# Respacing twelve late matrix units and loading the first expert inputs earlier in an attention and experts kernel

## What was changed

The places of the twelve late units change. With them move the helpers of DVE and POOL around chunk 0, and the queue of loads fetches the inputs of chunks 0 and 1 at (13, 24) in place of (14, 4). The loads of the experts' weights, and of `w_bound` and `head_sb`, which the two GRAM units wait for (`bound_loaded`), are issued where they were, at (11, 5), behind the loads of group 12.

```diff
-LATE_AT = ((12, 3), (12, 5), (12, 27), (14, 14), (14, 27), (14, 29), (15, 4), (15, 9), (15, 12), (15, 20), (15, 22),
-           (15, 29))
+LATE_AT = ((11, 26), (12, 4), (12, 24), (13, 28), (14, 7), (14, 18), (15, 4), (15, 8), (15, 11), (15, 16), (15, 22),
+           (15, 32))
 GRAM_Q, GRAM_K, LIMITS, ROUTE, P0A, P0B, T0, ROUTED0, BACK0, P1A, P1B, T1 = range(len(LATE_AT))
...
-                if at == 4 and g == GROUPS - 2:
+                if at == 24 and g == GROUPS - 3:
                     sp.wait_ge(weights.low_ready, 1)
...
+                if i == GROUPS - 3:
+                    if at == 26:
+                        opens.prepare_pool(pool)
+                    if at == 32:
+                        opens.att_lows(pool, 0, 0)
                 if i == GROUPS - 2:
-                    if at == 11:
-                        opens.prepare_pool(pool)
-                    if at == 13:
-                        opens.att_lows(pool, 0, 0)
-                    if at == 14:
+                    if at == 3:
                         opens.x_and_bias(pool, 0, 0, 0)
-                    if at == 32:
+                    if at == 26:
                         opens.roots(pool, 0)
...
-                if first and at == 11:
+                if i == GROUPS - 3 and at == 26:
                     opens.prepare_dve(dve)
-                if first and at == 12:
+                if i == GROUPS - 3 and at == 30:
                     opens.att_highs(dve, 0, 0)
-                if first and at == 30:
+                if first and at == 20:
                     opens.statistics(dve, 0, 0, unit_read, LATER * UNITS + P0B + 1)
                     opens.norm(dve, 0, 0, 3)
-                if second and at == 0:
+                if first and at == 28:
                     for stage in (4, 5):
                         opens.norm(dve, 0, 0, stage)
```

## The computation

```python
# x: (4, 2048, 256); 16 heads of 16; 8 experts of width 128
q, k = _rope(xn @ Wq.T), _rope(xn @ Wk.T)          # xn = layernorm(x), by heads
attn = softmax(q k^T / 16 + causal mask)
x = x + (attn @ v) @ Wo.T + bo
xn = layernorm(x)
gates = top2_softmax(cos(xn, centroids) + xn @ w_route.T)
x = x + sum_e gates[e] * (gelu(xn @ w1[e] + b1[e]) @ w2[e] + b2[e])
```

## Baseline

| | before |
|---|---|
| median of the runs | 1644.94 us |
| profiled execution, own time | 1644.18 us |
| its span | 1642.4 us |
| PE busy, share of the span | 1585.9 us, 97% |
| ACT busy | 1309.0 us, 80% |
| POOL busy | 799.1 us, 49% |
| DVE busy | 760.9 us, 46% |
| L921, exponentials of the scores: busy, idle before them | 1009.2 us, 87.5 us |

### One profiled run, no edit

The page is one execution under the profiler, slowest core; times in us unless marked ns, Lnnn a source line. Parts: engine busy times, 40 slices in busy tenths (PEclk is TensorE's granted clock), DMA queues, the critical chain, the costliest instruction groups (busy, mean ns, idle before and its releaser), DMA issues. The chain is left out here.

```text
span 1642.4 us, 32034 instructions
## 1 busy us (share of the span) xinstructions
PE 1585.9 (97%) x11815; PEld 856.4 (52%) x11815; DVE 760.9 (46%) x1788; ACT 1309.0 (80%) x1543; POOL 799.1 (49%) x644
## 2 busy tenths in 40 slices
PE   6899999999999999999999999999999999999998
PEld 5543433343333333333433333333588888888887
DVE  7532432334233333333211313133388787887887
ACT  6589999899898999989899999998755555465563
POOL 4653545446445464444542432435455655555552
PEclk9899999999999999999999999999999999999999
DMA  6996574746647366572847726610111212112100
GB/s 234 295 198 169 116 126 130 138 98 113 131 139 136 88 122 124 144 112 91 135 101 165 110 37 136 90 33 8 58 40 46 69 38 75 40 38 77 38 24 31
DMA packets 82749, 167.97 MB, mean 102 GB/s; under 512 B 10588, under 2 KB 39428, under 8 KB 74948
## 3 DMA queue, kind: packets, MB, share of 16 engines
q1 hardware_dynamic: 82628, 166.35, 45.1%
HBM read 99.20 MB, written 67.11 MB: 101 GB/s over the span
## 5 line engine op out<-in xcount | busy, mean ns | idle before, releaser
L921 ACT ACTIVATE b_probs<-bank 128x1024 f32<-128x1024 f32 x1088 | 1009.2, 1116 | 87.5 <-PE bank L744 85.0
L1001 POOL TENSOR_TENSOR b_probs<-b_probs,b_tri 128x512 f32<-128x512 f32 (+1 forms) x320 | 340.6, 1079 | 560.3 <-ACT b_probs L921 560.2
L764 PE MATMUL bank<-b_probs,b_v 128*32 128x512 f32 (+3 forms) x5120 | 582.8, 541 | 14.3 <-POOL b_probs L1001 10.5
L744 PE MATMUL bank<-b_q,b_k 48*128 48x512 f32 (+3 forms) x2560 | 434.7, 420 | 11.0 <-DMA b_v<-v_dram 6.9
L744 PEld LDWEIGHTS bank<-b_q,b_k 48*128 48x128 f32 x2560 | 204.4, 185 | 401.6 <-ACT b_probs L921 246.4
L1894 POOL TENSOR_TENSOR c_hid<-c_hid,c_hid 128x512 fp32r<-128x512 f32 x128 | 165.4, 1293 | 184.0 <-ACT c_hid L1858 183.4
L1855 ACT ACTIVATE c_hid<-bank,c_b 128x512 f32<-128x512 f32 x128 | 88.3, 690 | 187.8 <-PE bank L1740 184.9
L1936 DVE SCALAR_TENSOR_TENSOR c_acc<-bank,c_gates,c_acc 128x256 f32<-128x256 f32 x448 | 191.7, 474 | 68.4 <-PE bank L1773 68.0
L764 PEld LDWEIGHTS bank<-b_probs,b_v 128*32 128x32 f32 x5120 | 110.7, 108 | 203.7 <-issue 149.6
L1251 DVE STREAM_TRANSPOSE b_o<-bank 128x512 f32<-128x512 f32 x64 | 45.9, 717 | 353.5 <-PE bank L764 353.5
L1773 PE MATMUL bank<-c_w,c_hid 128*128 128x256 f32 x1536 | 209.5, 285 | 0.1
(11 more groups left out here) (140 smaller groups left out, 1153.1 us busy)
## 6 DMA issues: line engine op xcount, KB each, us to landing
parts_dram<-a_parts SPq DMA_DIRECT2D x64, 512.0 KB, 7.9
b_q<-parts_dram SPq DMA_DIRECT2D x90, 256.0 KB, 8.6
b_k<-parts_dram SPq DMA_DIRECT2D x90, 256.0 KB, 18.8
v_dram<-a_v SPq DMA_DIRECT2D x16, 1024.0 KB, 5.0
b_v<-v_dram SPq DMA_DIRECT2D x15, 1024.0 KB, 24.8
a_x<-x SPq DMA_DIRECT2D x16, 512.0 KB, 3.9
att_dram<-b_on SPq DMA_DIRECT2D x256, 32.0 KB, 1.7
c_att_sb<-att_dram SPq DMA_DIRECT2D x16, 512.0 KB, 4.5
```

The lines of the kernel that those rows point to most:

```text
L744: mm = pe.matmul(scores_slot(m)[:, side, part.columns], k_sb[g % 2][of, pair, part.keys], q_sb[g % 2][of, pair, part.tokens], start=True, ...
L764: mm = pe.matmul(bank[2 * HD * j:2 * HD * (j + 1), 6 + half[chunk], part.queries], v_heads[g % 2][:, part.kb, j, :], probs[(2 * n + j // 2 ...
L921: nc.scalar.activation(probs[m % PB][:], scores_slot(m), ACT.Exp, scale=1.0 / HD).then_inc(probs_ready, 1)
L1001: nc.gpsimd.tensor_tensor(of, of, tri_sb[:].unsqueeze(2).to_broadcast([P, 2, len(steps[n].masked), P]), ALU.mult).then_inc(probs_masked, 1)
```

## A guess before measuring

The prediction took the exponentials on ACT to set the pace in the late groups, running dry when PE makes no scores. Its terms, 1644.9 + 7.5 + 2 + 1, gave about 1655 us; it predicted 1654.5, between 1650 and 1658.5.

## Measured

The edit cost 0.71% of the run time.

| | before | after |
|---|---|---|
| median of the runs | 1644.96 us | 1656.92 us |
| ratio, 95% interval | | 1.0071, 1.0059 to 1.0084 |
| profiled execution, own time; its span | 1644.18; 1642.4 us | 1656.58; 1654.8 us |
| PE busy | 1585.9 us, 97% | 1588.4 us, 96% |
| ACT busy | 1309.0 us, 80% | 1309.2 us, 79% |

What grew is the time in which the exponentials wait for scores: 11.3 us more in the page's row of L921.

What follows compares the result with a forecast made beforehand.

Steps and rivals of the forecast that it cites:

- +7.5 us on that wait: At (11, 26), PE stands still for `head_sb` from about 886.8 to 894.3 us and ACT runs dry: +7.5 us.
- The low clock behind the wait: PE's rows after GRAM_Q's wait for `head_sb` run slower, as at the lower clock: +2 us.
- BACK0, the unit that turns the routing scores of chunk 0 back for DVE, one step earlier: One step earlier, BACK0 meets DVE in the normalisation of a finished chunk: +1 us, an estimate.
- Spacing: Late groups: each unit pays for its ring slot however far its neighbour is, so spreading units saves little: 0 us.
- the forecast's way to 1641 us: At GRAM_Q the load is in time; spacing pairs saves about 4 us: 1641 us; faster by over 0.2% given 0.04.

## Review

### Why the prediction was right, and which of its terms were off

The change made the kernel 12.0 us slower (1644.96 to 1656.92 us); the forecast was 1654.5, between 1650 and 1658.5. Its terms add up to 1655.4; why the forecast stands a little lower it doesn't say.

- **Main cause: the first unit, GRAM_Q, was put eleven steps ahead, in front of its data.** The forecast read from the trace before that PE would come to the place near 886.8 us and that the mask it waits for lands at 894.3, and put +7.5 us on that wait. After the change PE came there at 888.2, waited 8.29 us for that transfer, and ACT, which sets the pace of attention, stood idle for 11.79 us where the unit had cost 1.55. With this unit alone put six steps later in the changed kernel, PE did not wait and the kernel took 1646.52 us, 10.4 us less. With this unit alone moved in the kernel before, the same wait came (8.35 us, ACT idle for 12.04) and the kernel took 1651.74 against 1644.58 us, 7.2 us more.
- **The low clock behind the wait** was put at 2 us, an estimate from the 1.5 us behind the wait of 2.02 us in the earlier trace rows; the granted clock there was 0.50 from 1148.60 to 1151.61 us, so those rows were read rightly. After the change the granted clock was 1.00 from 887.17 to 888.20 us, ahead of the wait, and 0.50 from 896.53 to 900.20, behind it; the unit took 3.75 us where it takes 1.99, so 1.8 us. That a longer wait brings a little more was the author's estimate, and the traces show no such order: PE's rows next behind the wait took 1.9 us more in all after 8.29 us (the change), 2.4 after 8.35 (GRAM_Q alone moved) and 4.4 after 6.36 (the loads first).
- **BACK0, the unit that turns the routing scores of chunk 0 back for DVE, one step earlier** was put at 1 us, and this term was mis-sized: it cost 3.0 us of ACT's time in the trace. The reading was right that DVE would still be normalising a finished chunk, as it was before. But that work did not move and PE came to it about a step earlier, a step being near 1.8 us, so PE's wait for DVE grew from 0.30 to 2.27 us, and the granted clock fell to 0.52 behind it (1132.5 to 1134.5 us). With GRAM_Q already later, putting BACK0 back by one step took the kernel from 1646.52 to 1642.25 us, 4.3 us, the low clock after the wait included.
- **Spacing was put at 0**, as a unit was to pay for its slot however far its neighbour is; this term was off the other way. The four units that project chunks 0 and 1 (P0A, P0B, P1A, P1B) stood in two pairs before; spread out they cost ACT 3.73 us in place of 4.77. With both bad places mended, the new order took 1642.25 us against 1644.58, which is 0.999 of it (0.998 to 0.9999). So spacing and the earlier inputs together win about 2 us, just outside the error of the measurement; how that divides between them was not tried.
- **What the forecast did not see**: a second hold at the same place. With the mask and the matrix loaded ahead of the experts' weights, so that GRAM_Q started on time, the kernel took 1658.26 us, no better (four executions, 1651.51 to 1660.07). DVE, which has to free the unit's slot of the ring, was itself waiting until 896.3 us for a store of 32 KB pieces, issued from 890.20 us on, behind the weights in the same queue, and PE waited 6.36 us for the slot. In the changed kernel that wait, until 897.2 us, is hidden behind PE's own. So the wait for the mask was read rightly, but it was not the only bar to this place, and the forecast's way to 1641 us, with the load there in time, would not have opened by the load alone.

The two terms that were off, +1 for BACK0 and 0 for spacing, partly cancel in the trace (+2.0 and -1.0 us against the forecast), and that is luck. The traced execution after the change also lost 1.4 us ahead of the place and won 1.5 us at a wait for masks near the end, where the clock stayed full (1.00 from 1161.19 to 1165.00 us); neither is put down to the change.

### What to carry to other kernels

When work is moved earlier in a list that runs in order, look up when the last of its inputs lands and when the engine that must free its buffer gets there; here both came eight to ten us too late for the new place, and with the first alone mended no gain showed. When a unit moves by a step past work that doesn't move, count the whole step as a wait; here a step near 1.8 us added 1.97 us of it. A burst of loads on one queue also delayed the small stores behind it here: they were issued 24 us after their data were ready, and DVE waited 7.46 us for them. In a place that fits, spacing units in a ring of three slots saved 0.2 to 0.4 us for each unit of a pair: worth taking, but small beside the wait at GRAM_Q, for which ACT stood 11.79 us.

### What the runs showed of the hardware

A wait of about 2 us did not always cost PE its clock. Near the end of attention PE waited 2.00 to 2.02 us for masks in all six traces. In four of them value products that take 1.06 to 1.07 us at the full clock took 1.93 to 1.94 behind it, at a granted clock of 0.50; in two, that of the change and that with GRAM_Q alone moved, none did, at 1.00. After 2.24 us for DVE, with GRAM_Q later, the next score product took 1.21 us in place of 0.73, at 0.50. The three longer waits around GRAM_Q, of 6.36, 8.29 and 8.35 us, were all followed by rows at a granted clock of 0.50. So equal waits near 2 us differed in price by 1 to 2 us of ACT's time from one execution to the next.

DVE's product of 128x256 took 0.42 to 0.43 us in every row without an operation of POOL beside it, and 2.35 to 2.66 us in the one row of each of the six traces that fell beside POOL's addition of inputs and bias (128x1024) for more than 2 us; beside other operations of POOL, or 0.11 to 0.13 us of that one, it took 0.42 to 0.92 us. No run took that addition away, so the cause is not shown.

The stores of 32 KB, whose median from issue to landing over the whole run before is 1.7 us, held DVE for 7.46 us with the change. They were issued 24 us after their data were ready, as two loads of 512 KB ahead of them kept the issuing engine for 20.05 us, and they were issued behind 3.7 MB of loads, by the sizes of the issues, begun at (11, 5). In this trace what was issued last landed last: the matrix, issued at 886.39 us, landed at 895.2, `head_sb`, issued at 886.88, at 896.4, and DVE's wait for the stores, issued from 887.39 on, ended at 897.2.
